# One-core audio tower: output projection in four single tiles, an earlier chunk end, and step rows projected three times for two row groups

## The chip, the core and the metric

The kernel runs on one core of a Trainium2 chip. The time is device microseconds of one execution; the number that is compared is the median of several executions. Besides the timed runs there is one profiled execution, and every duration below comes from that one.

The core has a tensor engine (PE; the loads of its weights are listed apart as PEld), a vector engine (DVE), a scalar engine (ACT), GpSimd (POOL) and a sync engine (SP) that only starts transfers. Each engine works its own list strictly in order and waits on counting semaphores. An instruction that waits holds up everything behind it on its engine.

## What is computed

Tokens are made from the input by a projection, normalised, and sent through a forward and a backward selective state-space layer (Mamba). Cut to what matters here, for each direction:

```python
xi, z = split(x @ in_proj.T)
xc    = silu(causal_conv(xi) + conv_b)
dt, Bm, Cm = split(xc @ x_proj.T, [RANK, RANK + 16])      # RANK = 8, the "step rows"
delta = softplus(dt @ dt_w.T + dt_b)
h     = exp(delta * A) * h + delta * Bm * xc              # a scan over time, 16 states
y     = (sum over states of h * Cm + xc * D) * silu(z)
out   = y @ out_proj.T
```

The two directions are averaged, added to their input and normalised twice more (once with a gain and a shift, then with a residual), and the result is stored. The feed-forward part of the reference reduces to one more normalisation and residual here.

## The kernel before

**Tiling.** There are 64 sequences of 250 tokens. Two sequences (500 columns) make a chunk, and there are 32 chunks. Each chunk has two phases, forward (d = 0) and backward (d = 1), so 64 phases. A phase has 16 steps k = 0 to 15: eight pairs of states, times two halves (db) of the 256 inner channels. A place in the chunk is written (d, k) below, and n is the step's number within its phase or counted on into the next.

**A step.** ACT makes the decay `da` three steps ahead (`decay`, L726). PE fills a PSUM tile `g_ps` with B (`fill_g`), in one of two ways: for the state pairs 2, 4, 6 and 7 by eight transposes of `w`, which ACT has multiplied before (L348, L670); for the others by two bf16 matmuls (L488, L489), after which DVE multiplies by u (`times_b`, L963, steps 0 to 3, 6, 7, 10, 11). Then DVE scans over time (L976), POOL multiplies by C (`times_c`, L874), and PE adds up the states by eight transposes (`add_up`, L348 into `y_ps`), three steps late. There are two `g_ps` tiles, so `fill_g(n + 1)` waits for the scan of step n - 1.

**The front of the next phase** runs within the steps of the present one: convolution on PE at k = 0 to 3, `gates` (L390) at 4, `xproj` at 5, at 6 `turn_b` (L412, the transposes of B, called bt) and then `dt_proj` (L404) for the two halves db, `turn_u` (called ut) at 12 and 13. ACT answers each with a copy or an activation out of PSUM: silus and gates at 4, `dbl` at 5, `bt` (L651) at 6, softplus at 7, `ut` at 12 and 13. All of these use two PSUM banks `m_ps` in turn, in the order of the list `all_jobs`: job number j waits, on PE, until job j - 2 has been copied out (`bank`, L340; `drained`).

**The end of the chunk before** runs in the same steps. `out_proj` (L450) on PE makes two token tiles of four at (0,13) and the other two at (0,15), ACT copies them out (`out_half`, L688), POOL adds z at (1,6) (`add_z`), DVE takes statistics at (1,7) (`statistics`, STATS_Q), POOL works out the scale at (1,8) (`power`), ACT normalises at (1,9) (`norm_q`, L694), POOL adds the residual at (1,10) (three operations, L886 to L890), DVE takes statistics again at (1,12) (STATS_OUT), POOL at (1,13), and ACT writes the result at (1,15). Within a step ACT makes the decay first, then the front's work, then the copies of the projection, then its share of `w`, and `norm_q` last.

**x projection.** `xproj` makes the rows of `dbl`: rows 0 to 95 hold B and C three times (for the three bf16 parts), rows 96 to 103 the eight step rows. `dt_proj` reads rows 96 to 103 for both halves, with the weights `dtw` at the same rows.

Of the kernel before, what the change touches and what calls it, by code (L numbers as in the profile page):

```python
# [10 lines left out]
SEQS, T, DM = 64, 250, 128  # L11
K2 = 96
# [15 lines left out]
WRING = 3  # L28
XR = 3 * 2 * NS + RANK
DT0 = 3 * 2 * NS  # L30
BANK = 512
LEAD = BANK - TC
# [11 lines left out]

TURN, TAIL0, TAIL1, TOKENS = (0, 11), (0, 13), (0, 15), (1, 15)
STATS_Z, POW_Z, NORM_Z = (0, 1), (0, 3), (0, 7)
ADD_Z, STATS_Q, POW_Q, NORM_Q = (1, 6), (1, 7), (1, 8), (1, 9)
RESIDUAL, STATS_OUT, POW_OUT, NORM_OUT, STORE = (1, 10), (1, 12), (1, 13), (1, 15), (1, 15)

# [53 lines left out]
def all_jobs():  # L103
# [4 lines left out]
    for m in range(PHASES):  # L108
        i, d = divmod(m, 2)
        steps = front_jobs(m + 1) if m + 1 < PHASES else []  # L110
        steps += [(Y0, ("y", m - 1, 0)), (Y1, ("y", m - 1, 1))] if m > 0 else []
        steps += [(UT0, ("ut", m + 1, 0)), (UT1, ("ut", m + 1, 1))] if m + 1 < PHASES else []
        steps += [(TURN[1], ("turn", i + 1, 0))] if TURN[0] == d and i + 1 < NCH else []
        steps += [(TAIL0[1], ("tail", i - 1, 0))] if TAIL0[0] == d and i > 0 else []
        steps += [(TAIL1[1], ("tail", i - 1, 1))] if TAIL1[0] == d and i > 0 else []
        steps += [(TOKENS[1], ("tokens", i + 2, 0))] if TOKENS[0] == d and i + 2 < NCH else []
        jobs += [j for _, j in sorted(steps, key=lambda s: s[0])]
# [18 lines left out]
def audio_tower_kernel(nc, x_t, tok_w, tok_b, dirs, ln_g, ln_b, eye, eye3, minus_eye, out):  # L136


    with ExitStack() as ctx:  # L139
# [107 lines left out]
        for d, (in_w, conv_w, conv_b, xproj_w, dt_w, dt_b, a_log, d_skip, out_w) in enumerate(dirs):  # L247
            loads[d] += [(xiw[d], in_w[:, 0:DI]), (inw[d][:], in_w[:, DI:2 * DI]), (cwb[:, d], conv_w.partition_broadcast(128)), (convb[:, d], conv_b),
                      (xpw[:, d], xproj_w), (dtw[DT0:XR, d], dt_w), (dtb[:, d], dt_b), (a_neg[:, d], a_log),
                      (dskip[:, d], d_skip), (outw[:, d], out_w)]  # L250
        loads[0] += [(eyes[:], eye3)]
        loads[1] += [(lng[:], ln_g.partition_broadcast(TP)), (lnb[:], ln_b.partition_broadcast(TP))]
        LOADED = [16 * len(loads[d]) for d in range(2)]
        SETUP_FIRST = 1 + 1 + RING
        SETUP_DIR = TAPS + 2 + 1
# [24 lines left out]
        def _(sp):  # L280
            sp.dma_start(xin[0:K2], x_v[0]).then_inc(x_loaded, 16)
            for dst, src in first_loads:
                sp.dma_start(dst, src).then_inc(tokens_loaded, 16)
            for d in range(2):
                for dst, src in loads[d]:
                    sp.dma_start(dst, src).then_inc(loaded[d], 16)
# [9 lines left out]
            def write_c(m):  # L296

                wait_drained(sp, "xproj", m, 0)
                if m > 1:
                    sp.wait_ge(hc_ready, UNITS * (m - 1))  # L300
                sp.dma_start(c_rows[m % 2], dbl[m % 2][64 + NS:K2, :]).then_inc(c_written, 16)

# [36 lines left out]
        def _(pe):  # L339
# [61 lines left out]
            def dt_proj(p, db):  # L401
                wait_drained(pe, "xproj", p, 0)
                m = bank("dt", p, db)
                pe.matmul(m[:, 0:TC], dtw[DT0:XR, p % 2, db * 128:(db + 1) * 128], dbl[p % 2][DT0:XR, :],  # L404
                          start=True, stop=True).then_inc(job_filled, 1)
# [35 lines left out]

            def out_proj(c, part):

                for n in range(4):
                    wait_drained(pe, "y", 2 * c + n // 2, n % 2)
                m = bank("tail", c, part)
                for j in range(2):
                    at = (2 * part + j) * TP
                    for n in range(4):
                        mm = pe.matmul(m[0:TP, j * DM:(j + 1) * DM], yg[n // 2][:, n % 2, at:at + TP],  # L450
                                       outw[:, n // 2, n % 2, :], start=n == 0, stop=n == 3)
                mm.then_inc(job_filled, 1)

# [54 lines left out]
            pe.wait_ge(tokens_loaded, 16 * len(first_loads))  # L508
            pe.wait_ge(setup_dve, 1)
            tokens(0)  # L510
# [21 lines left out]
            for m in range(PHASES):  # L532
                i, d = divmod(m, 2)
                front = m + 1 < PHASES
                for k in range(UNITS):
# [20 lines left out]
                    if front:  # L556
                        if k == UT0:
                            turn_u(m + 1, 0)
                        if k == UT1:
                            turn_u(m + 1, 1)  # L560
                    if i + 1 < NCH and (d, k) == TURN:
                        turn(i + 1)
                    if i > 0 and (d, k) == TAIL0:
                        out_proj(i - 1, 0)
                    if i > 0 and (d, k) == TAIL1:
                        out_proj(i - 1, 1)
                    if i + 2 < NCH and (d, k) == TOKENS:
# [14 lines left out]
        def _(act):  # L582
# [148 lines left out]
            norm_z(0)  # L731
            act.wait_ge(setup_dve, 2)
            zt_copy(0)
# [22 lines left out]
            for m in range(PHASES):  # L756
                i, d = divmod(m, 2)
                front = m + 1 < PHASES
                for k in range(UNITS):
# [27 lines left out]
                    if i + 1 < NCH and (d, k) == TURN:  # L787
                        zt_copy(i + 1)
                    if i > 0 and (d, k) == TAIL0:
                        out_half(i - 1, 0)  # L790
                    if i > 0 and (d, k) == TAIL1:
                        out_half(i - 1, 1)
# [146 lines left out]
        def _(dve):  # L939

            dve.memset(xin[K2:K2 + 1, :, :], 1.0).then_inc(setup_dve, 1)
            dve.memset(zt[:], 0.0).then_inc(setup_dve, 1)
# [190 lines left out]
```

## Time and profile before

| | us |
|---|---|
| median of 3 timed runs | 3235.68 (3234.64 to 3235.7) |
| profiled execution, its own time | 3230.57 |
| span of the profiled execution | 3228.5 |
| busy: PE | 2932.0 (91%) |
| busy: DVE | 3015.3 (93%) |
| busy: ACT | 2999.4 (93%) |
| busy: POOL | 2935.3 (91%) |

The span is what the profile covers, from the first to the last instruction; the profiled execution's own time is 2 us more, and 5 us less than the median of the timed runs. Busy time of an engine is the time in which it worked on an instruction. In the timeline views a row has the start, the length, the engine and line, the operation with its tiles, how many instructions are merged, and in square brackets how long the engine had been idle and what ended that. Consecutive instructions overlap by some 0.1 us, so the distance of two starts is a little less than a length.

### The profile page before, as it was taken

The numbers are of one execution on the slowest core, as the hardware profiler recorded it, in microseconds if no ns is written. First come the engines' busy times: TensorE is split into PE (matmuls) and PEld (weight loads), VectorE is DVE, ScalarE is ACT, GpSimd is POOL, SyncE is SP. The second block draws the span as 40 slices with busy tenths as digits, with TensorE's granted clock in tenths as the row PEclk, the third lists the DMA queues.
The fourth block names the chain that finished last, engine by engine and source line by source line (L and its number), as shares of the span: only waits on it lengthen the run. The fifth ranks groups of instructions, "written<-read, shape, count | busy, mean of one in ns | idle before, by whom it ended". The sixth has DMA issues, their size and how long they took to land. (4 is left out here: it accounts for less than half of the span.)

```text
span 3228.5 us, 53223 instructions
## 1 busy us (share of the span) xinstructions
PE 2932.0 (91%) x18304; PEld 2233.1 (69%) x18304; DVE 3015.3 (93%) x2473; ACT 2999.4 (93%) x5626; POOL 2935.3 (91%) x1817
## 2 busy tenths in 40 slices
PE   7899999999999999999999999999999999999886
PEld 4676776776767767677677677676776776776765
DVE  5999999999999999999999999999999999999998
ACT  6999999999999999999999999999999999999995
POOL 4899999999999999999999999999999999999996
PEclk8999999999999999999999999999999999999998
DMA  3223222223222232222222222322222322222221
GB/s 90 95 78 99 92 92 92 90 86 98 93 86 91 84 99 92 92 92 82 93 92 92 92 92 78 99 92 92 92 79 97 96 95 90 87 84 99 87 88 58
DMA packets 102212, 290.52 MB, mean 90 GB/s; under 512 B 11376, under 2 KB 36155, under 8 KB 101947
## 3 DMA queue, kind: packets, MB, share of 16 engines
q1 hardware_dynamic: 101947, 287.12, 27.2%
q8 instruction: 150, 2.46, 0.3%
q14 instruction: 115, 0.94, 0.1%
HBM read 276.84 MB, written 10.24 MB: 89 GB/s over the span
## 5 line engine op out<-in xcount | busy, mean ns | idle before, releaser
L874 POOL TENSOR_TENSOR hc<-hc,c_all 128x1000 f32<-128x1000 f32 x1022 | 2343.1, 2312 | 214.3 <-DVE hc L976 213.9
L976 DVE TENSOR_TENSOR_SCAN hc<-da,g_ps 128x1000 f32<-128x1000 f32 x1024 | 2244.2, 2225 | 130.3 <-PE g_ps L348 60.3
L726 ACT ACTIVATE da<-delta,a_neg 128x498 f32<-128x498 f32 x2048 | 1331.3, 699 | 4.6 <-DVE hc L976 3.8
L348 PEld LDWEIGHTS y_ps<-ident,hc 128*125 128x125 f32 x8192 | 1049.1, 194 | 272.2 <-issue 182.4
L348 PE MATMUL y_ps<-ident,hc 128*125 128x128 f32 x8192 | 1117.6, 281 | 18.3 <-POOL hc L874 17.2
L670 ACT ACTIVATE w<-ut,bt 125x256 f32<-125x256 f32 x2048 | 891.9, 496 | 0.5 <-ACT bt L651 0.2
L348 PE MATMUL g_ps<-ident,w 125*128 125x125 f32 x4096 | 566.7, 284 | 225.3 <-DVE hc L976 214.1
L348 PEld LDWEIGHTS g_ps<-ident,w 125*128 125x128 f32 x4096 | 463.2, 146 | 272.6 <-DVE hc L976 251.4
L963 DVE TENSOR_TENSOR g_ps<-u,g_ps 128x1000 f32<-128x1000 f32 x512 | 608.4, 1188 | 39.1 <-PE g_ps L489 22.5
L381 PE MATMUL m_ps<-zt,convw 128*128 128x500 f32 x1024 | 475.8, 587 | 1.1 <-DVE a_neg L1007 1.1
L381 PEld LDWEIGHTS m_ps<-zt,convw 128*128 128x128 f32 x1024 | 189.9, 191 | 153.8 <-issue 124.1
L711 ACT ACT_TABLE_LOAD x191 | 245.1, 1283 | 3.4
L488 PE MATMUL g_ps<-dbl,pick 96*128 96x500 bf16 x512 | 199.0, 389 | 7.1 <-DVE hc L976 6.9
L489 PE MATMUL g_ps<-dbl,pick 96*128 96x500 bf16 x512 | 196.5, 384 | 0.0
L851 POOL TENSOR_TENSOR u<-delta,xc 128x500 f32<-128x500 f32 x128 | 159.2, 1244 | 0.8 <-ACT delta L643 0.8
L625 ACT ACTIVATE gate<-m_ps 128x500 f32<-128x500 f32 x128 | 75.2, 587 | 74.7 <-PE m_ps L390 74.7
L390 PE MATMUL m_ps<-zt,inw 128*128 128x500 f32 x256 | 123.0, 601 | 11.7 <-ACT xc L618 11.7
L404 PE MATMUL m_ps<-dbl,dtw 8*128 8x500 f32 x256 | 132.4, 622 | 0.1
L427 PE MATMUL m_ps<-xc,skipw 128*128 128x500 f32 x256 | 128.5, 584 | 0.0
L450 PEld LDWEIGHTS m_ps<-outw,yg 128*125 128x125 f32 x992 | 115.4, 187 | 15.1 <-ACT ut L657 10.1
L450 PE MATMUL m_ps<-outw,yg 128*125 128x128 f32 x992 | 120.5, 275 | 5.6 <-ACT ut L657 5.6
L397 PE MATMUL m_ps<-xc,xpw 128*104 128x500 f32 x256 | 117.8, 581 | 0.0
(76 smaller groups left out, 2159.5 us busy)
## 6 DMA issues: line engine op xcount, KB each, us to landing
c_all<-c_rows SPq DMA_DIRECT2D x512, 500.0 KB, 3.6
xin<-x_t SPq DMA_DIRECT2D x32, 375.0 KB, 7.5
out<-out_sb SPq DMA_DIRECT2D x31, 250.0 KB
c_rows<-dbl SPq DMA_DIRECT2D x64, 31.2 KB, 1.6
c_all<-f_conv_w SPq DMA_DIRECT2D x1, 512.0 KB
c_all<-b_conv_w SPq DMA_DIRECT2D x1, 512.0 KB
out<-out_sb SPq DMA_DIRECT2D x2, 125.0 KB
hc<-f_in_w SPq DMA_DIRECT2D x1, 128.0 KB
```

The costliest lines, as they stand in the source:

```text
L348: return pe.matmul(dst, src, ident[0:rows, 0:rows], start=first, stop=last, is_transpose=True, skip_group_check=True)
L381: mm = pe.matmul(columns(m), convw[d][:, k, db * 128:(db + 1) * 128], moving, start=k == 0, stop=k == TAPS - 1)
L450: mm = pe.matmul(m[0:TP, j * DM:(j + 1) * DM], yg[n // 2][:, n % 2, at:at + TP], outw[:, n // 2, n % 2, :], start=n == 0, stop=n == 3)
L488: pe.matmul(g[:, LEAD:BANK], pick[:, 2 * r, :], upper(dbl[p % 2][0:K2, :]), start=True, stop=True)
L489: pe.matmul(g[:, BANK:BANK + TC], pick[:, 2 * r + 1, :], upper(dbl[p % 2][0:K2, :]), start=True, stop=True).then_inc(b_filled, 1)
L670: op = act.activation(w[w_index(p, r) % WRING][:, e, j, :], ut[p % 2][:, j, :], ACT.Copy, scale=bt[p % 2][:, j, 2 * r + e:2 * r + e + 1])
L711: act.add_instruction(mybir.InstLoadActFuncSet(name=nc.get_next_instruction_name(), act_func_set_id=which, ins=[], outs=[]))
L726: op = act.activation(states(da[n % RING])[j].rearrange("p (s t) -> p s t", s=SC)[:, :, 1:T], steps, ACT.Exp, scale=a_neg[:, p % 2, db, 2 ...
L851: pool.tensor_tensor(u[p % 2][:, db, :], delta[p % 2][:, db, :], xc[p % 3][:, db, :], ALU.mult).then_inc(u_ready, 1)
L874: pool.tensor_tensor(hc, hc, c_all[:, pair % CRING].rearrange("p n t -> p (n t)"), ALU.mult).then_inc(hc_ready, 1)
L963: dve.tensor_tensor(g, u[p % 2][:, db, :].unsqueeze(1).broadcast_to([128, 2, TC]), g, ALU.mult).then_inc(dbx_ready, 1)
L976: dve.tensor_tensor_scan(h[n % HRING][:], da[n % RING][:], across(g_ps[n % 2]), 0.0, ALU.mult, ALU.add).then_inc(scanned, 1)
```

## The change

- `XR` grows from 104 to 120 rows. The step rows are now projected three times, to rows 80, 88 and 96 of `dbl`; the rows of C that the step needs stand at 104 to 119. `dtw` has its weights at rows 96 to 103 and again at 80 to 87, and zeros at the rest of rows 64 to 95. `dt_proj` reads rows 96 to 103 for the first half and rows 64 to 95 for the second.
- `out_proj` makes one tile at a time, at (0,12), (0,13), (0,14) and (0,15). On PE it comes after `turn_u` of the first half and before that of the second. ACT copies the pairs of tiles out at (0,14) and (1,0). In the job list the first pair now stands ahead of the second `ut`.
- The chunk's end comes earlier: add z (1,1), statistics (1,2), power (1,3), `norm_q` (1,5), residual (1,6), statistics (1,10), power (1,12).
- The weights of each direction are loaded by 15 transfers in place of 10, after a memset of `dtw` on DVE.

The core of the diff:

```diff
-XR = 3 * 2 * NS + RANK
+XR = 3 * 2 * NS + RANK + NS
 DT0 = 3 * 2 * NS
+C0 = DT0 + RANK
+DT1 = 64 + NS
...
-TURN, TAIL0, TAIL1, TOKENS = (0, 11), (0, 13), (0, 15), (1, 15)
+TURN, TAIL, TOKENS = (0, 11), ((0, 12), (0, 13), (0, 14), (0, 15)), (1, 15)
+OUT0, OUT1 = (0, 14), (1, 0)
 STATS_Z, POW_Z, NORM_Z = (0, 1), (0, 3), (0, 7)
-ADD_Z, STATS_Q, POW_Q, NORM_Q = (1, 6), (1, 7), (1, 8), (1, 9)
-RESIDUAL, STATS_OUT, POW_OUT, NORM_OUT, STORE = (1, 10), (1, 12), (1, 13), (1, 15), (1, 15)
+ADD_Z, STATS_Q, POW_Q, NORM_Q = (1, 1), (1, 2), (1, 3), (1, 5)
+RESIDUAL, STATS_OUT, POW_OUT, NORM_OUT, STORE = (1, 6), (1, 10), (1, 12), (1, 15), (1, 15)
...
-        steps += [(UT0, ("ut", m + 1, 0)), (UT1, ("ut", m + 1, 1))] if m + 1 < PHASES else []
+        steps += [(UT0, ("ut", m + 1, 0))] if m + 1 < PHASES else []
         steps += [(TURN[1], ("turn", i + 1, 0))] if TURN[0] == d and i + 1 < NCH else []
-        steps += [(TAIL0[1], ("tail", i - 1, 0))] if TAIL0[0] == d and i > 0 else []
-        steps += [(TAIL1[1], ("tail", i - 1, 1))] if TAIL1[0] == d and i > 0 else []
+        steps += [(TAIL[1][1], ("tail", i - 1, 0))] if TAIL[1][0] == d and i > 0 else []
+        steps += [(UT1, ("ut", m + 1, 1))] if m + 1 < PHASES else []
+        steps += [(TAIL[3][1], ("tail", i - 1, 1))] if TAIL[3][0] == d and i > 0 else []
...
-                      (xpw[:, d], xproj_w), (dtw[DT0:XR, d], dt_w), (dtb[:, d], dt_b), (a_neg[:, d], a_log),
+                      (xpw[:, d, :, 0:64 + NS], xproj_w[:, :, 0:64 + NS]), (xpw[:, d, :, C0:XR], xproj_w[:, :, 64 + NS:K2]),
+                      (dtw[DT0:C0, d], dt_w), (dtw[DT1:DT1 + RANK, d], dt_w), (dtb[:, d], dt_b), (a_neg[:, d], a_log),
...
+            loads[d] += [(xpw[:, d, :, at:at + RANK], xproj_w[:, :, K2:K2 + RANK]) for at in (DT1, DT1 + RANK, DT0)]
...
-                pe.matmul(m[:, 0:TC], dtw[DT0:XR, p % 2, db * 128:(db + 1) * 128], dbl[p % 2][DT0:XR, :],
+                first, last = ((DT0, C0), (64, DT0))[db]
+                pe.matmul(m[:, 0:TC], dtw[first:last, p % 2, db * 128:(db + 1) * 128], dbl[p % 2][first:last, :],
                           start=True, stop=True).then_inc(job_filled, 1)
...
                         if k == UT0:
                             turn_u(m + 1, 0)
+                    if i > 0 and (d, k) in TAIL:
+                        out_proj(i - 1, TAIL.index((d, k)))
+                    if front:
                         if k == UT1:
                             turn_u(m + 1, 1)
...
-                    if i > 0 and (d, k) == TAIL0:
+                    if i > 0 and (d, k) == OUT0:
                         out_half(i - 1, 0)
-                    if i > 0 and (d, k) == TAIL1:
+                    if i > 0 and (d, k) == OUT1:
                         out_half(i - 1, 1)
...
+            dve.memset(dtw[64:DT0, :, :], 0.0).then_inc(setup_dve, 1)
             dve.memset(xin[K2:K2 + 1, :, :], 1.0).then_inc(setup_dve, 1)
```

## Rows read from the trace of the kernel before

**Rows 1.** Page, part 1: busy us (share of the span) xinstructions, each engine.
```profile
PE 2932.0 (91%) x18304; PEld 2233.1 (69%) x18304; DVE 3015.3 (93%) x2473; ACT 2999.4 (93%) x5626; POOL 2935.3 (91%) x1817
```

**Rows 2.** Waits, whole span: who <- whom: us in total, times, longest us.
```profile
DVE hc L976 <- PE g_ps L348: 60.3, 34, 1.9
...
DVE stats L949 <- POOL s L890: 20.6, 30, 0.7
```

**Rows 3.** Timeline of DVE in one chunk: start, length, instruction, [idle before].
```profile
1551.44 2.23 DVE L976 TENSOR_TENSOR_SCAN hc<-da,g_ps 128x1000 f32<-128x1000 f32 x1
...
1572.22 2.24 DVE L976 TENSOR_TENSOR_SCAN hc<-da,g_ps 128x1000 f32<-128x1000 f32 x1 [1.94 <-PE g_ps L348]
...
1593.07 1.21 DVE L963 TENSOR_TENSOR g_ps<-u,g_ps 128x1000 f32<-128x1000 f32 x1 [0.48 <-PE g_ps L489]
```

**Rows 4.** Timeline of PE, fills at (0,4) and (0,7), and at (1,5).
```profile
1540.29 1.07 PE L348 MATMUL g_ps<-ident,w 125*128 125x125 f32 x8
...
1550.28 1.02 PE L348 MATMUL g_ps<-ident,w 125*128 125x125 f32 x8
...
1592.36 0.39 PE L488 MATMUL g_ps<-dbl,pick 96*128 96x500 bf16 x1
```

**Rows 5.** Timeline of ACT between those fills: first gate, copy of bt.
```profile
1542.30 0.59 ACT L625 ACTIVATE gate<-m_ps 128x500 f32<-128x500 f32 x1 [1.06 <-PE m_ps L390]
...
1547.94 0.22 ACT L651 ACTIVATE bt<-m_ps 125x64 f32<-125x64 f32 x1
```

**Rows 6.** Timeline of ACT at (1,9): norm_q and what follows it.
```profile
1509.69 1.64 ACT L694 ACTIVATE s<-s,shift,rstd 125x128 f32<-125x128 f32 x4
1511.24 0.70 ACT L726 ACTIVATE da<-delta,a_neg 128x498 f32<-128x498 f32 x1
```

**Rows 7.** Timelines of ACT and PE at (0,6) of chunk 28: bt copy, second dt matmul.
```profile
2834.88 0.21 ACT L651 ACTIVATE bt<-m_ps 125x64 f32<-125x64 f32 x1
...
2835.24 0.65 PE L404 MATMUL m_ps<-dbl,dtw 8*128 8x500 f32 x1
```

**Rows 8.** Timeline of PE, (0,12) to (0,15).
```profile
1563.95 1.07 PE L348 MATMUL g_ps<-ident,w 125*128 125x125 f32 x8 [1.68 <-DVE hc L976]
...
1565.30 1.04 PE L348 MATMUL y_ps<-ident,hc 128*125 128x128 f32 x8
...
1568.38 1.98 PE L450 MATMUL m_ps<-outw,yg 128*125 128x128 f32 x16 [0.20 <-ACT ut L657]
...
1571.07 1.02 PE L348 MATMUL g_ps<-ident,w 125*128 125x125 f32 x8
...
1572.80 0.39 PE L488 MATMUL g_ps<-dbl,pick 96*128 96x500 bf16 x1
```

**Rows 9.** Timeline of ACT, (0,11) to (0,13).
```profile
1565.18 0.58 ACT L607 ACTIVATE zt<-m_ps 128x500 f32<-128x500 f32 x1
...
1568.12 1.31 ACT L726 ACTIVATE da<-delta,a_neg 128x498 f32<-128x498 f32 x2
1569.33 0.59 ACT L657 ACTIVATE ut<-m_ps 125x512 f32<-125x512 f32 x1
1570.46 0.38 ACT L688 ACTIVATE s<-m_ps 125x256 f32<-125x256 f32 x1 [0.54 <-PE m_ps L450]
```

**Rows 10.** Windows: share busy, PE PEld DVE ACT POOL, then granted PE clock, DMA.
```profile
1512.00:1513.00 1.00, 1.00 (x7) 1.00 (x6) 0.87 (x2) 1.00 (x3) 1.00 (x2) 0.50 0.00 0
2837.00:2838.00 1.00, 1.00 (x7) 1.00 (x7) 1.00 (x1) 0.98 (x2) 1.00 (x2) 0.50 0.91 336
```

**Rows 11.** Timelines of PE (two fills in d = 1) and DVE (chunk 28).
```profile
1514.75 1.93 PE L348 MATMUL g_ps<-ident,w 125*128 125x125 f32 x8 [1.36 <-DVE hc L976]
...
1518.81 0.38 PE L348 MATMUL g_ps<-ident,w 125*128 125x125 f32 x2
...
2839.99 2.24 DVE L976 TENSOR_TENSOR_SCAN hc<-da,g_ps 128x1000 f32<-128x1000 f32 x1 [1.72 <-PE g_ps L348]
```

**Rows 12.** Timeline of SP at the start: one load of weights.
```profile
6.97 0.44 SPq L286 DMA_DIRECT2D eyes<-eye  x1
```

More of the change, by code:

```diff
@@ L253, in audio_tower_kernel @@
         LOADED = [16 * len(loads[d]) for d in range(2)]
-        SETUP_FIRST = 1 + 1 + RING
+        SETUP_FIRST = 1 + 1 + 1 + RING
         SETUP_DIR = TAPS + 2 + 1
@@ L283, in _ @@
                 sp.dma_start(dst, src).then_inc(tokens_loaded, 16)
+            sp.wait_ge(setup_dve, 1)
             for d in range(2):
@@ L300, in write_c @@
                     sp.wait_ge(hc_ready, UNITS * (m - 1))
-                sp.dma_start(c_rows[m % 2], dbl[m % 2][64 + NS:K2, :]).then_inc(c_written, 16)
+                sp.dma_start(c_rows[m % 2], dbl[m % 2][C0:XR, :]).then_inc(c_written, 16)
             def spread_c(pair):
@@ L440, in y_back, with out_proj @@
                 y_turn(p, db)
-            def out_proj(c, part):
-                for n in range(4):
[L445 to L452, printed above, removed]
+            def out_proj(c, tile):
+                part, j = divmod(tile, 2)
+                if tile == 0:
+                    for n in range(4):
+                        wait_drained(pe, "y", 2 * c + n // 2, n % 2)
+                m = bank("tail", c, part)
+                for n in range(4):
+                    mm = pe.matmul(m[0:TP, j * DM:(j + 1) * DM], yg[n // 2][:, n % 2, tile * TP:(tile + 1) * TP],
+                                   outw[:, n // 2, n % 2, :], start=n == 0, stop=n == 3)
+                if j == 1:
+                    mm.then_inc(job_filled, 1)
             def last_proj(d):
@@ L508, in _ @@
             pe.wait_ge(tokens_loaded, 16 * len(first_loads))
-            pe.wait_ge(setup_dve, 1)
+            pe.wait_ge(setup_dve, 2)
             tokens(0)
@@ L562, in _ @@
                         turn(i + 1)
-                    if i > 0 and (d, k) == TAIL0:
-                        out_proj(i - 1, 0)
-                    if i > 0 and (d, k) == TAIL1:
-                        out_proj(i - 1, 1)
                     if i + 2 < NCH and (d, k) == TOKENS:
@@ L731, in _ @@
             norm_z(0)
-            act.wait_ge(setup_dve, 2)
+            act.wait_ge(setup_dve, 3)
             zt_copy(0)
@@ L788, in _ @@
                         zt_copy(i + 1)
-                    if i > 0 and (d, k) == TAIL0:
+                    if i > 0 and (d, k) == OUT0:
                         out_half(i - 1, 0)
-                    if i > 0 and (d, k) == TAIL1:
+                    if i > 0 and (d, k) == OUT1:
                         out_half(i - 1, 1)
```

## The prediction, made before the changed kernel was run

> **What bounds the kernel now.** I read the page's busy shares first. All four engines are over nine tenths busy [rows 1], so no engine can be relieved by itself, and the question is where the most loaded one stands still. Next come the waits of DVE, the engine with the least idle time. Two kinds recur [rows 2]: some 1.94 us once a chunk for PE's transposes, and 0.70 us once a chunk for POOL's residual. The timeline shows the first at (0,15) and a third, 0.48 us at (1,6) [rows 3]. Together they are 3.1 us of a chunk; without them DVE would run without a break.
>
> Then I ask what holds PE at these places. In steps 4 to 7 a chain runs through three engines: a fill on PE, the gates, ACT's gate, ACT's copy of bt, the second dt matmul, the fill for step 8. The fill at (0,4) starts at 1540.29 once DVE has freed its tile; ACT's first gate starts at 1542.30 after a wait of 1.06 us for PE [rows 4, 5]. So ACT is tied to DVE's scan here. ACT copies bt at 1547.94 [rows 5]; the fill for step 8 starts at 1550.28, ends 1.02 us later, and the scan of step 8 starts at 1551.44, 0.14 us after that [rows 3, 4]. DVE shows no idle time there, yet the scan started at the usual hand-off after the fill. **The chain has no slack**: whatever is put into it delays DVE. In d = 1 of the kernel before, the statistics at (1,7) stand on DVE beside this chain and cover its lateness.
>
> **Step rows in two row groups.** The second dt matmul uses the bank that bt used, so PE waits until ACT has copied bt out. In chunk 28 that copy came late, from 2834.88 for 0.21 us, and the matmul started at 2835.24, 0.15 us after its end [rows 7]; a hand-off of the same size stands in all 64 phases. The wait sets the start, and the row group doesn't. By then the first dt matmul has streamed, and there is nothing left to run beside. Cost and gain: 0; bounds: a gain of up to two passes of 0.65 us [rows 7] in each phase, or a loss of 0.1 us a phase for 16 more columns of weights that load beside a running matmul. The Trainium skill, "TensorE: Matmul & The Clock Gate", Part 3 (packing small matmuls), says that matmuls in distinct row groups run concurrently. By that rule the pair would cost PE one matmul and not two; the wait for bt's copy speaks against it here, and the rule's result is a rival below.
>
> **The chunk's end begun early, and what it puts into the chain.** Two stalls go. The statistics move from (1,7) to (1,2), ahead of the scan that ACT's gate is tied to, so the gate at (1,4) comes later against ACT, ACT is no longer late, and (1,6) looks like (0,6), which has no stall: -0.48 us. The residual runs at (1,6) and its statistics at (1,10), four steps later: -0.70 us.
>
> But `norm_q` moves from (1,9) to (1,5). There it stands on ACT after `dbl` and ahead of the copy of bt at (1,6). It takes ACT 1.55 us (1509.69 to 1511.24) [rows 6]. Queued behind it: the decay, the copy of bt, softplus. Who waits: PE at the second dt matmul, and behind that matmul the state sums and the fill for step 8. The statistics that covered such lateness are gone from (1,7). With a chain without slack in (0,4) to (0,8), the same chain in d = 1 is now 1.55 us longer than DVE's own work: **+1.55 us** in each of chunks 1 to 30 (chunk 0 has no chunk before it, the last has no front). Below this it can only fall if ACT comes to the gate earlier than PE, which is what it waits for already. POOL's early additions (add z after (1,1), scale at (1,3)) fall into steps 0 to 3, in which POOL waits for DVE; the residual then waits for `norm_q`, but its results are read four steps later: 0.
>
> **The projection in four tiles.** Before: the fill of (0,13) starts at 1563.95, ut follows, and the state sums start at 1565.30; the double projection starts at 1568.38, the fill of (0,15) at 1571.07, the next at 1572.80 [rows 8]. From the fill to the fill is one fill and one sum, 1.73, so each is about 0.87; a tile is (1571.07 - 1568.38 - 0.87) / 2 = 0.91. After:
> 1. Tile 0 at 1565.30 needs the bank of `turn`, which ACT copies from 1565.18 for 0.58 us [rows 9]; with 0.14 for the hand-off it starts at 1565.90.
> 2. Sums 0.87 and tile 0.91: the fill of (0,14) starts at 1567.68. Fill 0.87, tile 1 0.91: ut of the second half starts at 1569.46; it takes 0.6 and is ready at 1570.06. ACT stood there at 1569.33 before [rows 9].
> 3. Four transposes take 0.44 (1565.30 less 1563.95 less a fill of 0.91) and the sums 0.87, so the fill of (0,15) starts at 1570.77, 0.30 earlier than 1571.07.
> 4. ACT copies ut at 1570.06 (0.5), makes a decay (1568.12 to 1569.33, 1.21), and copies the first two tiles out from 1571.77 for 0.38 [rows 9]. Tile 2 needs their bank: 1572.29.
> 5. Tile 2 0.91 and sums 0.87: the fill of (1,0) starts at 1574.07, and DVE's product follows 0.71 later (1592.36 to 1593.07) [rows 3, 4]: 1574.78.
>
> Before, the scan of (0,15) started at 1572.22 and takes about 2.16 in a row of scans, so the product of (1,0) started at 1574.38. The stall is split in two and grows by 0.4. The reason: PE has the same tiles to do before the fill of (0,15), a third one before the next fill, and two new waits on ACT for banks. I take +0.36 in 31 chunks; bounds -0.3 (no second wait) and +0.7 (twice the sum).
>
> **The clock.** At 1512 the granted clock is 0.50 [rows 10], the lower level, 1.2 GHz, after PE had waited for DVE. The fill at 1514.75 takes 1.93 us in place of 1.07 [rows 8, 11], and the next fill comes 4.06 us later, at 1518.81. Before, this cost DVE nothing, as its statistics at (1,12) lay between. They now lie at (1,10): PE's idle time there grows, and DVE then has nothing but scans. From a fill to the scan after the next fill it is 4.06 + 1.02 + 0.13 = 5.2 at the lower clock against two scans of 2.16: a stall of 0 (higher clock) to 1.0 us. I take 0.5, in 30 chunks. The longer wait at the second dt matmul is a new idle stretch. In chunk 28 the clock was at 0.50 just behind the dt matmuls and DVE waited 1.72 us [rows 10, 11]. Between 0 and 1.72 I take 0.4, as it was rare so far.
>
> **Start.** Each direction has five more loads; one takes SP 0.44 us [rows 12]. That is 2.4 us at most, once, beside the first chunk's normalisation: 0.
>
> **The sum.** 30 x (1.55 - 0.48 - 0.70) = 11; tail 31 x 0.36 = 11; clock 30 x (0.5 + 0.4) = 27; together +49 us. The profiled execution's own time of 3230.6 (span 3228.5) becomes 3280. The median of the timed runs, 3235.7, lies 5 us above it, so I forecast **3285 us**.
>
> **Rivals.**
> 1. The chain has cover after all (faster). Mechanism: ACT reaches the bt copy at (1,6) no later than it did against the scan, as `norm_q` fills time that ACT spends waiting for the gates. It decides at one point: the bt copy within 7.7 us of the fill at (1,4), as in 1547.94 - 1540.29. Then -0.48, -0.70 and -0.3 remain: 30 x -1.18 + 31 x -0.3 = -45 us, 3191. Against it: ACT waits for the gates ahead of `norm_q`, not behind it. Chance 0.10.
> 2. Row groups pay: PE saves up to 1.3 us at step 6, which takes most of the 1.55 back: 49 - 39 = +10, 3246. Against it: the bank. Chance 0.07.
> 3. No cost by the clock and a gain in the tail: 11 - 9 = +2, 3238, no measurable change. Chance 0.07.
> 4. The clock falls in more places, as a different length of chunk brings PE's idle stretches elsewhere, (0,12) among them, where PE is late already. With 1.0 for the end of d = 1, 0.9 for dt and 0.7 in the tail: 11 + 22 + 57 = +90, 3326. Chance 0.18.
> 5. My forecast: 0.58.
>
> **Chances and range.** 0.2%, some 6.5 us, is about what a measurement of this kernel can tell from no change. Faster: rival 1, 0.10. Same: rival 3, 0.07. Slower: the rest, 0.83. The range leaves out rival 1 and the ends of rivals 3 and 4: 3238 to 3335.
>
> **What would show it.** Right: on ACT at (1,5), `dbl`, then `norm_q`, then a decay and bt; PE's second dt matmul there 0.14 after that copy, idle time of PE of over 1 us before it; DVE's scan of (1,8) waiting for PE's transposes by 1.5 us; no idle time at (1,6) and none for the residual; at (0,15) and (1,0) two waits that add to 2.3. Wrong: a scan of (1,8) that doesn't wait, or a second dt matmul that starts beside the first. The prediction fails if DVE's waits in a chunk sum to no more than 3.1 us.

## The result, and the profile after

The changed kernel takes **3342.07 us** (median of 4 executions, 3340.33 to 3342.74) against 3235.16 (4 executions beside it, 3233.81 to 3235.7). The ratio is **1.033**, 95% interval 1.0312 to 1.0348: 107 us slower. The forecast was 3285 us, range 3238 to 3335: the sign was right, and the loss is twice the one forecast and outside the range. The profiled execution takes 3341.77, its span is 3339.7.

The page, part 1, of the changed kernel; it answers to [rows 1].

```profile
PE 2943.3 (88%) x18304; PEld 2261.9 (68%) x18304; DVE 3030.3 (91%) x2474; ACT 3005.9 (90%) x5626; POOL 2940.9 (88%) x1817
```

Hardly more work, but 111 us more span (3339.7 against 3228.5): the time went into waiting. The waits of all engines (who <- whom: us in total, times, longest us), which answer to [rows 2]; lines moved by 7 to 9.

```profile
ACT ut L665 <- PE m_ps L355: 153.2, 93, 4.3
DVE hc L985 <- PE g_ps L355: 131.5, 97, 4.1
PE m_ps L412 <- ACT bt L659: 43.0, 30, 1.4
DVE g_ps L972 <- PE g_ps L498: 41.3, 61, 7.0
POOL s L894 <- ACT s L702: 37.1, 30, 1.3
DVE hc L985 <- ACT da L734: 27.0, 35, 0.8
```

DVE waits 131.5 us for PE's transposes in place of 60.3, 97 times in place of 34. The wait for the residual is gone. PE's wait for the copy of bt (L412) is new: 30 times 1.4. The last line, DVE behind ACT's decay `da`, is put down to the wrong engine in 31 of its 35 waits, as the timeline below shows: they are waits for PE too, 24.9 us. From here on I read one typical chunk, which starts at 1575.98 and takes 102.40 us; the same chunk of the kernel before takes 98.94. Over chunks 1 to 30 the mean is 102.58 against 99.00, and 30 x 3.58 = 107 us, so the middle chunks hold 107 of the 111 us.

Timeline of DVE in that chunk, every row with a wait; it answers to [rows 3].

```profile
1594.55 1.21 DVE L972 TENSOR_TENSOR g_ps<-u,g_ps 128x1000 f32<-128x1000 f32 x1 [0.49 <-PE g_ps L498]
...
1618.99 2.24 DVE L985 TENSOR_TENSOR_SCAN hc<-da,g_ps 128x1000 f32<-128x1000 f32 x1 [0.76 <-PE g_ps L355]
1622.03 2.24 DVE L985 TENSOR_TENSOR_SCAN hc<-da,g_ps 128x1000 f32<-128x1000 f32 x1 [0.81 <-ACT da L734]
1624.89 1.21 DVE L972 TENSOR_TENSOR g_ps<-u,g_ps 128x1000 f32<-128x1000 f32 x1 [0.62 <-PE g_ps L498]
...
1652.79 4.36 DVE L985 TENSOR_TENSOR_SCAN hc<-da,g_ps 128x1000 f32<-128x1000 f32 x2 [1.46 <-PE g_ps L355]
...
1672.75 4.40 DVE L985 TENSOR_TENSOR_SCAN hc<-da,g_ps 128x1000 f32<-128x1000 f32 x2 [1.96 <-PE g_ps L355]
```

These are (0,6), (0,14), (0,15), (1,0), (1,8) and (1,14): 6.10 us a chunk, where the kernel before had 3.12. That is 2.98 of the 3.46 by which the chunk grew; the other 0.48 is DVE's own busy time (15.0 us over 31 chunks), mostly as instructions in an unbroken row overlap by some 0.1 us and three more rows are broken here. The wait at (0,15) names a decay of ACT, but that decay belongs to (1,1), three steps on. What the scan needs is its fill, on PE from 1620.88 for 1.02: it ends 0.13 before the scan starts.

Not every chunk looks like this one. In chunks 1 to 3 and 21 to 30 there is a low clock behind the second dt matmul, and then (1,8) waits 2.2 to 3.1 us (4.1 in chunk 28) and (1,14) mostly 0.4 to 0.8. Most of these chunks take 102.4 to 102.8 all the same: the place of the loss changes within one execution, and its size hardly does.

Timelines of ACT and of PE from step 5 to step 13 of d = 1; the rows answer to [rows 5 to 7] and [rows 11].

```profile
1646.09 0.57 ACT L644 ACTIVATE dbl<-m_ps 120x500 f32<-120x500 f32 x1
1646.56 1.65 ACT L702 ACTIVATE s<-s,shift,rstd 125x128 f32<-125x128 f32 x4
1648.11 1.30 ACT L734 ACTIVATE da<-delta,a_neg 128x498 f32<-128x498 f32 x2
1649.31 0.21 ACT L659 ACTIVATE bt<-m_ps 125x64 f32<-125x64 f32 x1
...
1669.30 0.60 ACT L665 ACTIVATE ut<-m_ps 125x512 f32<-125x512 f32 x1 [2.15 <-PE m_ps L355]
```

```profile
1647.65 0.58 PE L412 MATMUL m_ps<-dbl,dtw 8*128 8x500 f32 x1
1649.66 1.07 PE L412 MATMUL m_ps<-dbl,dtw 32*128 32x500 f32 x2 [1.44 <-ACT bt L659]
...
1651.64 1.02 PE L355 MATMUL g_ps<-ident,w 125*128 125x125 f32 x8
...
1661.26 1.07 PE L355 MATMUL g_ps<-ident,w 125*128 125x125 f32 x8 [0.82 <-DVE hc L985]
...
1666.48 1.93 PE L355 MATMUL g_ps<-ident,w 125*128 125x125 f32 x8 [3.27 <-DVE hc L985]
...
1670.77 1.84 PE L355 MATMUL g_ps<-ident,w 125*128 125x125 f32 x8
```

The chain is as forecast: `dbl`, `norm_q`, a decay, bt, and 0.14 us behind bt's end the second dt matmul; the fill at 1651.64 ends at 1652.66 and the scan of (1,8) starts 0.13 later, after a wait of 1.46.

The windows behind the last two fills (share busy of PE, PEld, DVE, ACT, POOL, then the granted clock, DMA), as in [rows 10].

```profile
1662.00:1663.00 1.00, 1.00 (x12) 1.00 (x9) 0.99 (x6) 1.00 (x3) 1.00 (x2) 1.00 0.00 0
1666.00:1667.00 1.00, 0.52 (x3) 0.52 (x4) 1.00 (x2) 1.00 (x2) 1.00 (x1) 0.50 0.94 332
1670.00:1671.00 1.00, 1.00 (x7) 1.00 (x7) 0.78 (x1) 1.00 (x2) 0.77 (x4) 0.50 0.07 16
```

The clock falls to 0.50 (1.2 GHz) while PE waits, and is still at that level at the next fill. Both fills take 1.9 us, one behind the other, and the scan of (1,14) waits for the second.

### The profile page after: what moved, and what is told of

The parts are those of the page before. It is cut to its first block, busy times and chain, and to the rows that moved or that the text cites. A ratio compares the mean times of both kernels' runs of the same rounds, so it can differ in the third digit from the quotient of the medians.

```text
span 3339.7 us, 53172 instructions
## 1 busy us (share of the span) xinstructions
PE 2943.3 (88%) x18304; PEld 2261.9 (68%) x18304; DVE 3030.3 (91%) x2474; ACT 3005.9 (90%) x5626; POOL 2940.9 (88%) x1817
## 4 chain that ended last, share of the span: by engine, by line
ACT 42%; PE 24%; DVE 18%; issue 12%; DVEq 0%; POOL 0%; ACTq 0%; POOLq 0%
ACT da L734 17%; ACT w L678 10%; DVE hc L985 8%; DVE g_ps L972 7%; PE g_ps L355 7%; PE y_ps L355 6%; ACT L719 5%; PE m_ps L397 3%; PE m_ps L458 3%; PE m_ps L355 2%; DVE stats L958 2%; ACT z L608 1%; ACT out_sb L713 1%; ACT delta L651 1%; PE m_ps L412 1%
## 5 line engine op out<-in xcount | busy, mean ns | idle before, releaser
L985 DVE TENSOR_TENSOR_SCAN hc<-da,g_ps 128x1000 f32<-128x1000 f32 x1024 | 2253.8, 2230 | 227.8 <-PE g_ps L355 131.5
L355 PE MATMUL g_ps<-ident,w 125*128 125x125 f32 x4096 | 586.9, 291 | 280.1 <-DVE hc L985 278.9
L355 PEld LDWEIGHTS g_ps<-ident,w 125*128 125x128 f32 x4096 | 490.4, 151 | 322.3 <-DVE hc L985 316.0
L665 ACT ACTIVATE ut<-m_ps 125x512 f32<-125x512 f32 x128 | 76.0, 594 | 153.2 <-PE m_ps L355 153.2
L412 PE MATMUL m_ps<-dbl,dtw 8*128 8x500 f32 (+1 forms) x256 | 136.9, 628 | 43.1 <-ACT bt L659 43.0
L458 PE MATMUL m_ps<-outw,yg 128*125 128x128 f32 x992 | 134.5, 279 | 26.5 <-ACT s L696 13.4
```

The costliest lines, as they stand in the source:

```text
L355: return pe.matmul(dst, src, ident[0:rows, 0:rows], start=first, stop=last, is_transpose=True, skip_group_check=True)
L985: dve.tensor_tensor_scan(h[n % HRING][:], da[n % RING][:], across(g_ps[n % 2]), 0.0, ALU.mult, ALU.add).then_inc(scanned, 1)
```

## The experiments

A place is (d, k) as before. Each ratio is against the kernel before, run beside it; its interval is in brackets. A "low stretch" is a stretch of a trace with a granted clock of 0.50. The names e1, p1, v1 and so on stand for the runs in what follows.

**Undo one move in d = 1 at a time.** First `norm_q` one step later, behind bt's copy:

```diff
-ADD_Z, STATS_Q, POW_Q, NORM_Q = (1, 1), (1, 2), (1, 3), (1, 5)
-RESIDUAL, STATS_OUT, POW_OUT, ... = (1, 6), (1, 10), (1, 12), ...
+ADD_Z, STATS_Q, POW_Q, NORM_Q = (1, 1), (1, 2), (1, 3), (1, 6)
+RESIDUAL, STATS_OUT, POW_OUT, ... = (1, 7), (1, 10), (1, 12), ...
```

> The changed kernel with norm_q one step later, at (1,6) behind the copy of bt, and the residual at (1,7). My theory, that norm_q ahead of the copy of bt holds PE's second dt matmul and through it the fill for step 8: the wait of the scan at (1,8), 1.46 us, falls to 0.2 us or less in each of 30 chunks, and the time falls from 3342 by 30 x 1.4 = 42 us to about 3300, while the wait of 1.96 us at (1,14) stays. Rival, that the length of a chunk is set by where the granted clock falls: the time stays between 3330 and 3345, and what goes at (1,8) comes back at (1,14) or elsewhere.

Measured (e1): 3246.01 us, 1.0041 [1.0028, 1.0053]. Neither theory. The wait at (1,8) went, as mine said, with a smaller one of 0.66 new at (1,10). But in 23 of 30 chunks the wait at (1,14) went too, which I had put down to the statistics, and they still stand at (1,10). PE waits just as long before the fill behind them, in every chunk, here in chunk 15:

```profile
1621.99 1.07 PE L355 MATMUL g_ps<-ident,w 125*128 125x125 f32 x8 [3.28 <-DVE hc L985]
```

3.28 us of idle time, and the fill takes 1.07, at the full clock (windows 1616 to 1626: 1.00). In the next chunk of the same execution it is otherwise:

```profile
1720.91 1.93 PE L355 MATMUL g_ps<-ident,w 125*128 125x125 f32 x8 [3.27 <-DVE hc L985]
```

Here the windows from 1720 to 1725 are granted 0.50, and (1,14) waits; 7 of 30 chunks are of this kind. So neither the idle time just before a fill nor the order of the work decides by itself at which clock it runs.

Next the statistics alone, back to (1,12):

```diff
-RESIDUAL, STATS_OUT, POW_OUT, ... = (1, 6), (1, 10), (1, 12), ...
+RESIDUAL, STATS_OUT, POW_OUT, ... = (1, 6), (1, 12), (1, 13), ...
```

> The changed kernel with the last statistics back at (1,12) and the scale after them at (1,13). My theory, that DVE lost what lay between its scans of (1,12) and (1,13) while PE was at the lower clock: the wait of 1.96 us at (1,14) falls to 0.2 us or less, ACT waits less for ut and comes earlier to (0,4), so that the wait of 0.49 us at (0,6) goes too; 30 x 2.45 = 74 us less, about 3268. The wait at (1,8) stays at 1.46. Rival, that the wait at (1,14) is due to PE's own work and late POOL: at most 0.5 us of a chunk goes, 3325 or more.

Measured (e2): 3314.03 us, 1.0254 [1.0239, 1.0269]. Between the two. The wait at (1,14) is gone, and in most chunks the one at (0,6) with it, but the low clock now begins behind the second dt matmul in most chunks. One row each of PE's and DVE's timelines and of the windows:

```profile
1641.91 2.00 PE L412 MATMUL m_ps<-dbl,dtw 32*128 32x500 f32 x2 [1.42 <-ACT bt L659]
```

```profile
1647.71 4.51 DVE L985 TENSOR_TENSOR_SCAN hc<-da,g_ps 128x1000 f32<-128x1000 f32 x2 [4.11 <-PE g_ps L355]
```

```profile
1644.00:1645.00 1.00, 1.00 (x5) 1.00 (x6) 0.00 (x0) 0.98 (x2) 1.00 (x2) 0.50 0.00 0
```

(1,8) waits 4.11 where 1.46 is the order of the work. In chunk 10, which has no low stretch there, it waits 1.44: the clock's share of that one wait is 2.7 us.

Both edits together:

> Both edits together on the changed kernel. If the two waits are separate mechanisms their gains add: 42 + 74 = 116 us less than 3342, about 3226, under the 3235 of the kernel before, with two waits left, those at (0,14) to (1,0), 2.2 us together. If they share a cause, the gain is that of the larger alone: about 3268 or more.

Measured (e3): 3236.11 us, 1.0013 [1.0003, 1.0022]. The two waits of d = 1 are gone; the tail's three remain (0.71 + 0.80 + 0.61), and the one of 0.66 at (1,10), as in e1, where `norm_q` now holds up softplus. The low clock is almost gone. Taking one wait away gave 96 (e1) and 28 us (e2), both together 106: the effects don't add.

**Keep PE busy and leave the order as it is.** If the clock is the larger part, work that changes nothing else must bring it back. 24 transposes of a tile of zeros are added into `y_ps`, whose sums stay what they are, where PE waits 3.27 us:

```diff
+            def keep_busy(db):
+                pe.wait_ge(zeroed, 1)
+                for _ in range(6):
+                    for j in range(NT):
+                        turned(y_ps[db][0:TP, j * 128:(j + 1) * 128], zeros[:], 128, first=False, last=False)
...
+                    if i > 0 and front and (d, k) == (1, 11):
+                        keep_busy((n - LAG) % 2)
```

> The changed kernel with 24 transposes of a tile of zeros on PE, added onto the state sums after the sums of (1,11), in a place where PE waits 3.3 us for DVE; the result doesn't change. They take about 24 x 0.11 = 2.6 us, which the wait covers. If the lower granted clock makes the wait of 1.96 us at (1,14): the clock stays at 1.00 there, the fills at (1,12) and (1,13) take 1.0 in place of 1.9 us, the wait goes, and with it that of 0.49 at (0,6): about 3268. If the lost cover on DVE alone makes it, at either clock: no change, 3342, or longer by what the added transposes hold up.

Measured (e4): 3320.17 us, 1.0272 [1.0257, 1.0288], 22 us better than the change. Again between. The low clock left (1,14) and came back at two other places (DVE's timeline, (0,14) and (1,8)):

```profile
1612.07 2.24 DVE L997 TENSOR_TENSOR_SCAN hc<-da,g_ps 128x1000 f32<-128x1000 f32 x1 [2.23 <-PE g_ps L357]
...
1646.56 2.24 DVE L997 TENSOR_TENSOR_SCAN hc<-da,g_ps 128x1000 f32<-128x1000 f32 x1 [2.16 <-PE g_ps L357]
```

After these I held that the low stretch moves to the next weak place when one is mended, so all of them must be filled at once:

```diff
+BUSY = {(0, 10): 1, (0, 11): 3, (1, 10): 1, (1, 11): 6}     # times 4 transposes
...
                             dt_proj(m + 1, 0)
+                            if i > 0 and d == 1:
+                                keep_busy(0, 3)
                             dt_proj(m + 1, 1)
```

> The changed kernel, whole, with transposes of zeros added onto the state sums at four places where PE waits: 12 between the two dt matmuls of d = 1 (1.3 us in a wait of 1.44), 24 at (1,11), 12 at (0,11), 4 each at (0,10) and (1,10). The result doesn't change. My theory, that the waits by themselves cost some 0.7 us a chunk and that the rest of the 3.46 us comes from the lower clock behind PE's idle stretches: the lower clock is nearly gone, a chunk takes 99.6 us in place of 102.4 with a wait of 1.44 us left at (1,8), and the time falls to about 3260. Rival, that the order of the work makes the loss at either clock: 3315 or more.

Measured (e5): **3253.94 us, 1.0067** [1.0053, 1.0081]. Chunks 1 to 30 have no low stretch. In the waits of DVE the long ones at the lower clock are gone (the first line answers to 131.5 us in 97 above), and PE stands busy in the wait for bt:

```profile
DVE hc L1000 <- PE g_ps L358: 66.8, 62, 1.5
DVE g_ps L987 <- PE g_ps L508: 28.0, 35, 7.4
DVE hc L1000 <- ACT da L748: 26.1, 33, 0.8
```

```profile
1608.11 0.58 PE L415 MATMUL m_ps<-dbl,dtw 8*128 8x500 f32 x1
1608.62 1.58 PE L358 MATMUL y_ps<-ident,zeros 128*125 128x128 f32 x12
1610.12 1.10 PE L415 MATMUL m_ps<-dbl,dtw 32*128 32x500 f32 x2
```

The mean chunk is 99.73, 0.73 over before: 30 x 0.73 = 22 us is what the order of the work costs with the clock held up. **The other 30 x (102.58 - 99.73) = 85 us of the 107 are the clock**, 2.8 a chunk. By place over the 30 chunks, the changed kernel less e5: 45 us at (1,14), 15 at (1,8), 13 at (0,6), 4 elsewhere, and 8 in DVE's own busy time. No run has zeros in the wait for bt alone, so whether they would do there what moving `norm_q` did stays untested.

**The three parts alone.** The kernel before with the new rows, row groups and weights only:

> The kernel before with the step rows projected three times and the second dt matmul in another row group, and nothing else of the change. My theory, that this matmul starts when bt has been copied out of its bank and not sooner: no change, within 0.1% (3 us) of the kernel before, and the second dt matmul still starts 0.14 us behind the copy of bt. Rival, that distinct row groups let the two matmuls run beside each other: the fill for step 8 comes 0.5 to 1 us earlier in each phase; the chain to (0,8) gets slack, and the time falls by up to 10 us.

Measured (p1): 3230.39 us, 0.9997 [0.9988, 1.0006]. PE at step 6 (and the end of bt's copy on ACT, 1548.07):

```profile
1547.21 0.28 PE L418 MATMUL m_ps<-ident,dbl 16*125 16x16 f32 x1
1547.22 0.68 PE L410 MATMUL m_ps<-dbl,dtw 8*128 8x500 f32 x1
1547.34 0.47 PE L418 MATMUL m_ps<-ident,dbl 16*125 16x16 f32 x3
1547.74 1.54 PE L410 MATMUL m_ps<-dbl,dtw 8*128 8x500 f32 x3
```

The last row merges three passes; the two of the second matmul (1.07 in the changed kernel's trace) end at 1549.28 and so begin at 1548.21, 0.14 behind the copy. The bank holds the second matmul, and the group it reads makes no difference. This trace has no low stretch in chunks 1 to 30, a mean granted clock of 0.994 against 0.964 before, and the same chunk of 98.94: in the kernel before, each of chunks 1 to 30 has a low stretch from (1,10) on, where DVE had cover, and it cost nothing.

The four single tiles only:

> The kernel before with the projection in four single tiles alone. My theory: the wait of 1.94 us at (0,15) becomes three waits, at (0,14), (0,15) and (1,0), of 0.76 + 0.80 + 0.62 = 2.18 us as in the changed kernel, so 0.24 us a chunk more in 31 chunks, +7 us or 0.2%. Rival, that shorter lumps on PE help by themselves and the waits come from the early end of the chunk: the three waits sum to under 1.5 us, 14 us less or better.

Measured (p2): 3260.48 us, 1.0089 [1.0075, 1.0102], 29 us and not 7. The three waits are as expected, 0.71 + 0.80 + 0.62. Every chunk has a low stretch; where it costs DVE nothing the chunk takes 99.33, 0.39 over before, which would be 12 us in all. In the others (0,8) waits up to 1.58 or (0,14) over 2 at the lower clock, which makes the rest.

The early chunk end only:

> The kernel before with the early end of the chunk alone, in the order of the changed kernel. My theory, that norm_q ahead of the copy of bt and the lower clock that follows PE's longer waits make nearly all of the loss: a wait of 1.45 us or more at (1,8) in each chunk, none at (1,6), none for the residual, PE at the lower clock behind the second dt matmul or at (1,12) in nearly all chunks, and a time of 3300 to 3340. Rival, that the loss needs the parts together: under 3260.

Measured (p3): 3336.03 us, 1.0323 [1.0309, 1.0337], as my theory said and nearly as in the whole change. Here (1,8) waits about 3 us behind the dt matmuls at the lower clock, and in 16 of 30 chunks (0,8) waits up to another 1.58. The parts give -1, +29 and +105, the whole +107: they don't add either.

**What the row groups can do when no bank holds them.** The kernel before with bt's transposes behind both dt matmuls (PE makes bt at step 8, ACT copies it behind softplus), and the same with the second row group:

```diff
-            (XPROJ, ("xproj", m, 0)), (BT, ("bt", m, 0)), (DT, ("dt", m, 0)), (DT, ("dt", m, 1))]
+            (XPROJ, ("xproj", m, 0)), (DT, ("dt", m, 0)), (DT, ("dt", m, 1)), (BT, ("bt", m, 0))]
```

> The kernel before with bt behind both dt matmuls in the order of banks: PE makes it at step 8, ACT copies it out after softplus. The second dt matmul then needs no bank that ACT has to copy first, and bt's copy leaves the chain to the fill for step 8. Rows as before, both matmuls in one row group. My theory: the four passes of dt still follow one another, 0.5 us apart, and the fill for step 8 comes some 0.2 us earlier or at the same place; no change within 0.3%. Rival, that the wait for bt is what makes the chain long: the fill comes 0.5 us or more earlier and the time falls by 0.3% or more.

> The same with the step rows projected three times and the second dt matmul in the other row group; beside the run before it this shows what the row groups give where no bank holds the second matmul back. If matmuls in distinct row groups run beside each other, the second one starts within 0.1 us of the first and the pair takes about 1.1 us in place of 2.0. If not, its first pass starts 1 us behind. For the time: the same as that run within 0.3%, as DVE has no wait in this place.

Measured (b8, b8r): 3229.3 us, 0.9992 [0.9983, 1.0001], and 3228.99, 0.9993 [0.9984, 1.0002]. The pair on PE, first without and then with the second group:

```profile
1547.17 1.94 PE L404 MATMUL m_ps<-dbl,dtw 8*128 8x500 f32 x4
```

```profile
1547.35 1.11 PE L410 MATMUL m_ps<-dbl,dtw 8*128 8x500 f32 x4
```

1.94 us become 1.11: the pair does run side by side. The time stays, as DVE has no idle time at (0,8) in either kernel, nor in the one before, so that an earlier fill there gives it nothing.

**A better order.** One step earlier is all that takes the residual's wait away, with `norm_q` behind bt:

```diff
-ADD_Z, STATS_Q, POW_Q, NORM_Q = (1, 6), (1, 7), (1, 8), (1, 9)
-RESIDUAL, ... = (1, 10), ...
+ADD_Z, STATS_Q, POW_Q, NORM_Q = (1, 5), (1, 6), (1, 7), (1, 8)
+RESIDUAL, ... = (1, 9), ...
```

> The kernel before with the chunk's end one step earlier and no more: add z (1,5), statistics (1,6), scale (1,7), norm_q (1,8), residual (1,9), last statistics at (1,12) as before. Nothing moves into the chain to (1,8), and the statistics still stand on DVE before that step. My theory: the residual's wait of 0.70 us goes and nothing else changes; 30 x 0.70 = 21 us less, a ratio of 0.994 if the lower clock stays where it costs nothing. Rival, that the shorter chunk brings the lower clock to places where it costs: a ratio of 0.998 or more.

Measured (v2): 3229.74 us, 0.9992 [0.9983, 1.0001]. The rival. The residual's 0.70 is gone, and a chunk without low stretches that cost takes 98.17 in place of 98.94; but 26 of 30 have one right behind the dt matmuls of d = 0, where PE had no idle time at all, and then (0,8) waits up to 1.58 (chunks of about 99). An earlier try (`norm_q` at (1,7), early add z and scale):

> The kernel before with the early end of the chunk in another order: add z, statistics and scale at (1,1), (1,2), (1,3) as in the change, but norm_q at (1,7) behind softplus, the residual at (1,8), the last statistics at (1,12) and their scale at (1,13) as before; projection and step rows as before. My theory: the waits of 0.48 us at (1,6) and of 0.70 us for the residual go and nothing comes in their place, 30 x 1.18 = 35 us less than the kernel before, a ratio of 0.989. Rival, that any early end pays by PE's clock what it saves: a ratio of 0.998 or more.

Measured (v1): 3242.75 us, 1.0035 [1.0022, 1.0047], a miss for my theory. In 17 of 30 chunks (1,8) waits 0.5 to 1.6 us behind a low stretch. In 10 others (1,15) waits 0.6 to 0.9, in two of these chunks with no low stretch at all, so this miss is not the clock alone. Four kernels then asked whether the clock alone stands between the order of v2 and its 98.17: zeros in the idle times at (0,10), (0,11), (1,10), (1,11); a shorter dt pair (bt behind it, two row groups); both; and both with zeros at (1,7) too.

> The kernel before with the chunk's end one step earlier, plus transposes of zeros in PE's idle times at the ends of the steps: 12 at (0,11), 4 at (0,10), 8 at (1,10), 16 at (1,11). Theory: the 21 us that the one-step move should have brought (its chunks without a low clock take 98.17 us against 98.94) were taken by the lower clock, which there begins right behind the step-row matmuls at (0,6), where PE is not idle; zeros elsewhere keep the clock only if it is earlier idleness that makes it fall there. If so, lows vanish, no wait over 0.3 at (0,8), chunk 98.2, ratio 0.993. Rival: the short matmuls of step 6 themselves are followed by the low clock once a low has happened, whatever the end of the chunk does: waits of 1.5 us at (0,8) stay, ratio 0.998 or more.

Measured (v2b): 3217.53 us, 0.995 [0.9937, 0.9962], between the two; the low clock stayed ahead of (0,8) in 20 of 30 chunks.

> The one-step-earlier chunk end, with the step rows in two row groups and the transposes of bt after both dt matmuls, so that the pair takes 1.1 us in place of 1.94 and no wait for bt's copy stands between them. Theory: the low clock of the one-step version begins behind the long stretch of step-row matmuls; with it shortened the low clock leaves (0,8), chunk 98.2 us, ratio 0.993. Rival: the low clock depends on the idle times at the ends of the phases, which are untouched: waits at (0,8) as before, ratio 0.998 or more.

Measured (v3): 3228.53 us, 0.9986 [0.9977, 0.9995]. It left (0,8), as I expected, and a wait came at (1,10) in about every second chunk (99.6 to 100.1 us; 98.1 to 98.5 in the others); for the time, a miss.

> Both together: short pair of step-row matmuls and transposes of zeros in PE's idle times at (0,10), (0,11), (1,10), (1,11). Theory (the clock took the gain): no low clock in the middle chunks, waits of DVE only 1.94 at (0,15) and 0.48 at (1,6), chunk 98.2, ratio 0.9925 (3208). Rival: the zeros delay fills and cost as much as the clock, ratio 0.997 or more.

Measured (v4): 3227.55 us, 0.9983 [0.9974, 0.9992], again a miss. Still at (1,10), behind a fill at (1,7) before which PE had waited 1.55 us. The last one:

```diff
-BUSY = {(0, 10): 1, (0, 11): 3, (1, 10): 2, (1, 11): 4}
+BUSY = {(0, 10): 1, (0, 11): 3, (1, 10): 2, (1, 11): 4, (1, 7): 3}
```

> The version with the short pair of step-row matmuls, the one-step-earlier chunk end and zeros in the idle times, and 12 more transposes of zeros at (1,7), ahead of the fill at which PE waits 1.55 us for DVE and behind which the lower clock begins in the chunks of 99.8 us (window 1499 to 1503: 0.74, 0.50, 0.50, 0.56). Theory (the lower clock is all that stands between this order and its full-clock chunk of 98.15 us): lows gone in the middle chunks, no wait at (1,10), ratio 0.993 (3210 us). Rival: the clock falls at yet another place, ratio 0.997 or more.

Measured (v5): **3209.1 us, 0.993** [0.9916, 0.9944], 23 us faster than the kernel before. No low stretch is left in chunks 1 to 30, whose mean is 98.31. Part 1 of its page, the zeros among its groups (busy us and mean ns, then idle time), and its waits of DVE for transposes:

```profile
PE 3029.7 (94%) x19880; PEld 2346.0 (73%) x19880; DVE 3011.1 (94%) x2474; ACT 3001.8 (94%) x5626; POOL 2934.3 (92%) x1818
```

```profile
L356 PE MATMUL y_ps<-ident,zeros 128*125 128x128 f32 x1576 | 196.9, 273 | 0.0
```

```profile
DVE hc L995 <- PE g_ps L356: 59.2, 32, 2.1
```

PE is busy 98 us more than before (3029.7 against 2932.0 in [rows 1]), and the kernel is faster. DVE's one large wait is the tail's at (0,15), which this version leaves as it was [rows 2].

## Why the prediction was right in sign and wrong in size

**`norm_q` ahead of bt: right.** +1.55 was forecast at (1,8), 1.46 was measured in the typical chunk, with the order on ACT and the hand-off behind bt as described; e5 shows it unmixed with the clock (1.48).

**The two waits that go: right for one and a half.** The residual's 0.70 went; POOL waits for `norm_q` instead (37.1 us in 30) and nobody waits for that. The 0.48 at (1,6) went, but 0.49 came at (0,6). I had compared (1,6) with (0,6) as if the latter could not change. e4 and e5 tie this to the clock: with (1,14) mended, (0,6) has no wait. The path is argued and not shown: at the lower clock ACT's ut waits 2.15 us at (1,12), and ACT would bring that lateness into the next chunk.

**The tail: the sum right, the places wrong.** I forecast waits of 2.30 in two places. There are three, as the scan of (0,14) waits too: 0.76 + 0.81 + 0.62 = 2.19. I had followed the fills from (0,14) on and set each against DVE's old times, but not the fill of (0,14) itself, though my numbers held it: 1567.68 + 1.02 + 0.13 = 1568.83, with DVE ready at 1572.22 - 1.94 - 2.16 = 1568.12, a wait of 0.71. The growth of 0.36 that I took a chunk compares with 0.39 in p2's chunks in which the clock cost nothing; but only 0.2 of that is waiting (0.71 + 0.80 + 0.62 against 1.94), so the agreement is partly luck.

**Row groups: right.** 0 forecast, 0.9997 measured, and no sign of the loss of 0.1 us a phase that the bounds allowed for the wider weights, for which I had no row. The bank is why the pair doesn't run side by side: p1's second matmul still starts 0.14 behind the copy. Where the bank is free the pair takes 1.11 us in place of 1.94 (b8r, b8). That agrees with the Trainium skill, "TensorE: Matmul & The Clock Gate", Part 3 (packing small matmuls), by which matmuls placed in different tiles of the array run concurrently. The time didn't move even there, as DVE doesn't wait for that fill in d = 0; in the order of the change, where it does, no run has the bank free.

**The clock: the step that failed.** I took 0.5 + 0.4 = 0.9 us a chunk, 27 us, and had bounds of 1.0 and 1.72. e5 puts the clock at 85 us, 2.8 a chunk. Two things were wrong in the term.

First, for (1,14) I let the clock recover before the second fill: 4.06 + 1.02 + 0.13 = 5.2. Measured, from fill 1666.48 to scan 1672.75, are 6.27, as the second fill took 1.84 in place of 1.02 and began 4.29 later in place of 4.06. The price was 1.96 in the typical chunk and 1.5 in the mean, where the upper bound was 1.0, and it has the wait at (0,6) behind it, 0.4 in the mean, which I did not price.

Second, I treated the term as a sum of two places, each with a bound of its own. Rival 4 named the mechanism (the clock falls in more places), with the prices 1.0, 0.9 and 0.7; it gave 3326, the nearest of the cases, with a chance of 0.18. In e2 and e4 the same kernel with one place mended waits at another. At the dt matmuls the clock's share in e2 was 2.7 us, where my bound was 1.72, from a chunk in which PE had waited for bt no longer than usual.

**The rest of the sum: right in total, in part by luck.** All other steps came to 22 us, and e5 measures 22. But DVE's waits in e5 grow by 0.50 a chunk and not by 0.73; the rest is DVE's own busy time, which I had put at nothing.

**What brings the loss on, and what stays open.** `norm_q` ahead of bt's copy is the change that brings the loss: the early chunk end alone (p3) costs 105 us, and moving `norm_q` back behind the copy (e1) returns 96 of 107. Of the loss, 22 us are order and 85 the clock. What stays open is why the clock falls at one place and not at another. The same idle time of 3.27 us left it at 1.00 in most chunks of e1 and went with 0.50 in 7, and in v2 it fell behind the short step-row matmuls without idle time. Filling all the places named (e5, v5) settled it, and filling some of them (e4, v4) didn't. The Trainium skill, "TensorE: Matmul & The Clock Gate", Part 1 ("A second HAM failure mode: psum-queue depth-cycling"), describes another kernel in which PE idles briefly and often between groups of matmuls and the clock swings between its levels; e5 and v5 agree with that in so far as filling the idle times ended it; the fall in v2 behind a busy PE is of another kind. No run here separates the length of the idle times from where they lie.

## What to carry to other kernels

In these runs a lower clock cost nothing where the engine behind PE had cover (before, p1) and up to 2.7 us at one place where it hadn't (e2). So price it at every place where PE is on the path, over two fills and not one, and don't add the places: the loss moves. When a change makes PE wait, test it once with harmless work in all the waits at once; the difference is the clock's share, and the rest is the order of the work. Filling a single wait understates the share: e4 gave back 22 of the 85 us. The mean granted clock says little by itself: 0.964 and 0.994 gave the same time (before, p1), 0.961 gave 107 us more (the change).

## What the runs showed that I had not expected

- Doing more work on PE made the kernel faster: 1576 transposes of zeros, 197 us of PE's time, in the version with 3209.1 us.
- A matmul that reads another row group can start ahead of transposes that stand before it in PE's order: in p1 a dt matmul has its start at 1547.22 and bt's other three transposes at 1547.34 and later. The Trainium skill, "TensorE: Matmul & The Clock Gate", Part 3 ("The mechanism"), says that matmuls start and end strictly in order; by these records the starts don't in every case, and "strictly in order", as I put it of the engines at the outset, is too strong for PE.
- The clock fell behind matmuls of few rows with PE busy throughout: in v2 the windows from 1540 to 1548 have PE at 1.00 busy, the last of them with its weight loads at 0.26, and the next window is granted 0.50.
- One and the same order of work and idle time before a fill went with either level of the clock in neighbouring chunks of one execution (e1, chunks 15 and 16).
